# Relative-position attention stage: bias added in place in PSUM, and a new order of its steps

## The edit

The relative stage is built with `in_place=True`: the bias is added to the scores in their PSUM banks, and maximum and subtraction read PSUM; only the subtraction writes E. With that the pair of the scores is released by the subtraction (`scored = sub_ready`) and no longer by the bias add. The places of the stage's steps are replaced; the period in the table stays 9.2.

```diff
     "relative": (9.2, {
-            "QK": 0.0, "V": 1.2, "S0": 4.5, "bias0": 6.9, "max0": 9.0, "sub0": 11.0, "exp0": 15.4, "T0": 14.1,
-            "S1": 8.7, "bias1": 9.9, "max1": 13.1, "sub1": 13.4, "exp1": 17.7, "T1": 17.8, "T0c": 19.2,
-            "T1c": 20.0, "kc": 2.8, "kbd": 11.2, "qc": 3.4, "vc": 4.0, "ZO": 20.6, "z": 25.4, "norm": 24.2,
-            "y": 23.8, "res": 27.3, "sq": 30.2, "var": 27.9, "ln": 31.1, "close": 32.9, "vz": 12.8}),
+            "QK": 0.0, "V": 1.7, "S0": 4.6, "bias0": 7.0, "max0": 10.8, "sub0": 11.7, "exp0": 12.6, "T0": 14.5,
+            "S1": 9.1, "bias1": 12.7, "max1": 14.5, "sub1": 14.6, "exp1": 15.8, "T1": 17.7, "T0c": 16.9,
+            "T1c": 19.5, "kc": 2.0, "kbd": 8.7, "qc": 3.3, "vc": 3.8, "ZO": 21.0, "z": 23.3, "norm": 28.1,
+            "y": 27.0, "res": 30.0, "sq": 29.5, "var": 28.0, "ln": 32.4, "close": 34.5, "vz": 10.0}),
...
             mha(nc, k, "L3_attn", False, "qkv", c(bq="L3_attn_bq", bk="L3_attn_bk", bv="L3_attn_bv"),
-                DH ** -0.5, PLACES["relative"], has_wo=False, bias=d["L3_attn_bias"], early=relative, ahead=(joint,))
+                DH ** -0.5, PLACES["relative"], has_wo=False, bias=d["L3_attn_bias"], early=relative, ahead=(joint,), in_place=True)
```

## The program it belongs to

```python
def _L3_attn_ref(x, Wq, bq, Wk, bk, Wv, bv, rel_emb):
    q, k, v = heads(x @ Wq + bq), heads(x @ Wk + bk), heads(x @ Wv + bv)
    scores = jnp.einsum('bhid,bhjd->bhij', q, k) / jnp.sqrt(jnp.float32(dk))
    bias = rel_emb[:, pos[:, None] - pos[None, :] + (L - 1)]
    attn = jax.nn.softmax(scores + bias[None], axis=-1)
    return jnp.einsum('bhij,bhjd->bhid', attn, v).transpose(0, 2, 1, 3).reshape(B, L, D)
# in the chain: x = _layernorm(x + _L3_attn_ref(x, ...), axis=-1)
```

## The kernel as it stood

| what | value |
| --- | --- |
| time, median of 3 runs | 4904.94 us (4902.16 to 4905.48) |
| the profiled execution: its time, its span | 4904.07 us, 4902.3 us |
| busy share of the span: TensorE matmul, VectorE, ScalarE, GpSimd | 91%, 71%, 63%, 31% |
| first VectorE instruction of the relative stage | at 3670.46 us |
| first VectorE instruction of the stage after it | at 3970.66 us |
| granted TensorE clock from 3700 to 3900 us | 1.00 |

### Its profile

How to read it: one execution, slowest core, us unless ns; L and a number is a source line. 1 busy time by engine, 2 the same in 40 slices (tenths; PEclk the granted TensorE clock), 3 DMA queues, 4 the chain that set the end, 5 groups by cost and what they waited for, 6 DMA issues and landing times. The chain is left out here.

```text
span 4902.3 us, 101317 instructions
## 1 busy us (share of the span) xinstructions
PE 4467.0 (91%) x37623; PEld 2943.4 (60%) x37623; DVE 3459.8 (71%) x5386; ACT 3088.7 (63%) x5449; POOL 1518.5 (31%) x1948
## 2 busy tenths in 40 slices
PE   8999978899968997999999999779979989999888
PEld 6767656557757774444444444456657767777665
DVE  7877777567864336889999995653349966666747
ACT  5766667565664335888888888652247854444356
POOL 3434335114415770000000000037736622222327
PEclk9999989899989998999999999889999999999999
DMA  2000000000021113000000000401130000000110
GB/s 104 2 2 3 2 1 1 1 1 2 2 71 39 53 53 112 1 1 1 1 1 1 1 1 1 127 24 52 53 105 4 2 2 1 2 2 1 56 55 36
DMA packets 124457, 119.54 MB, mean 24 GB/s; under 512 B 19536, under 2 KB 104528, under 8 KB 123216
## 3 DMA queue, kind: packets, MB, share of 16 engines
q1 hardware_dynamic: 106576, 77.38, 5.1%
q0 software_dynamic: 17408, 35.69, 2.5%
HBM read 82.60 MB, written 30.41 MB: 23 GB/s over the span
## 5 line engine op out<-in xcount | busy, mean ns | idle before, releaser
L2263 POOL TENSOR_TENSOR L_xattn_E<-L_xattn_E,L_xattn_rz 128x256 f32<-128x256 f32 x16 | 10.2, 635 | 1268.4 <-DVE L_xattn_rz L2419 1268.4
L1360 POOL DMA_INDIRECT L_ffn_xg<-L_ffn_xrows,L_ffn_take x272 | 263.2, 968 | 314.0 <-DVE L_ffn_take L1644 231.8
L1420 PEld LDWEIGHTS L_ffn_ps<-L_ffn_down,L_ffn_mT 128*128 128x128 f32 x1904 | 247.6, 191 | 105.3 <-issue 78.9
L1366 POOL DMA_INDIRECT L_ffn_yrows<-L_ffn_yo,L_ffn_put x272 | 268.4, 987 | 94.2 <-issue 54.6
L1402 PE MATMUL L_ffn_ps<-L_ffn_up,L_ffn_xT 128*128 x544 | 258.9, 558 | 19.9 <-issue 8.6
L2499 POOL TENSOR_TENSOR L_xattn_E<-L_xattn_E,L_xattn_rz 128x1024 f32<-128x1024 f32 x64 | 123.8, 1934 | 468.8 <-DVE L_xattn_rz L2719 468.8
L1420 PE MATMUL L_ffn_ps<-L_ffn_down,L_ffn_mT 128*128 x1904 | 259.3, 276 | 2.4 <-DVE L_ffn_yo L1666 1.3
L1829 PE MATMUL L_attn_ps<-L_attn_mix,L_attn_wck 128*128 128x512 f32 x512 | 240.6, 592 | 0.0
L1845 PE MATMUL L_attn_ps<-L_attn_rl,L_attn_wcv 128*128 128x512 f32 x512 | 240.6, 592 | 0.0
L1503 ACT ACTIVATE L_ffn_mT<-L_ffn_ps 128x512 f32<-128x512 f32 x136 | 81.2, 597 | 236.3 <-PE L_ffn_ps L1411 236.3
L1655 DVE TENSOR_TENSOR L_ffn_m<-L_ffn_b,L_ffn_ps 128x512 f32<-128x512 f32 x136 | 93.6, 688 | 183.6 <-PE L_ffn_ps L1402 183.6
(11 more groups left out here) (617 smaller groups left out, 13393.1 us busy)
## 6 DMA issues: line engine op xcount, KB each, us to landing
L_ffn_row_hot<-L_ffn_yrows SPq DMA_DIRECT2D x32, 256.0 KB, 2.9
L_ffn_col_hot<-L_ffn_yrows SPq DMA_DIRECT2D x32, 256.0 KB, 3.3
L_ffn_w<-in_L_ffn_e_W SPq DMA_DIRECT2D x32, 256.0 KB, 4.4
L_ffn_xrows<-L_ffn_xtok SPq DMA_DIRECT2D x42, 192.0 KB, 2.1
L_ffn_xg<-L_ffn_xrows,L_ffn_take POOLq DMA_INDIRECT x272, 2.5
L_ffn_yrows<-L_ffn_yo,L_ffn_put POOLq DMA_INDIRECT x272, 2.3
main_x<-in_xT SPq DMA_DIRECT2D x8, 512.0 KB, 7.5
main_ctx<-in_ctxT SPq DMA_DIRECT2D x4, 1024.0 KB, 11.6
```

What stands on the lines that cost most here:

```text
L1360: pool.indirect_dma_start(xg[t % RING][:], None, xrows, bass.IndirectOffsetOnAxis(ap=take[:, t:t + 1], axis=0)) \
L1366: pool.indirect_dma_start(yrows, bass.IndirectOffsetOnAxis(ap=put[:, t:t + 1], axis=0), yo[t % RING][:], None).then_inc(scattered[t % RING ...
L1420: g = pe.matmul(ps[1][:, 3, 0:P], mT[u][0:rows[a], a * P:(a + 1) * P], down[0:rows[a], bass.ds(at + a * P, P)], start=(a == 0), stop=(a == ...
```

## Timing with the edit

The kernel needs nearly the same time, 0.26% less.

| | before | after |
| --- | --- | --- |
| median of 12 runs each | 4903.14 us (4899.02 to 4911.62) | 4891.56 us (4887.88 to 4897.70) |
| ratio after to before, 95% interval | | 0.9974 (0.9966 to 0.9982) |
| span of the profiled execution | 4902.3 us | 4892.9 us |
| relative stage, from its first VectorE instruction to that of the next stage | 3670.46 to 3970.66: 300.2 us | 3674.96 to 3961.34: 286.4 us |
| one tile in the steady part | 8.79 us | 8.32 us |

The kernel became 0.26% faster, about 11.6 us. In the two profiles the stage itself is 13.8 us shorter; the stages ahead of it came out 4.5 us longer in the second profile, which is why the spans differ by only 9.4 us.

A forecast was written before the change was run, and what follows sets the result against it. VectorE was taken to bound the relative stage: 13.4 us saved by the subtraction, less 1.4 and 0.7 us, net 11.3, less 1 to 2 us of new waits; forecast 4894.5 us, range 4888 to 4902 us.

The forecast's parts named there:

- VectorE bounds the stage, so a tile is the sum of its work: Relative stage: VectorE's large groups show almost no idle time ahead, so the net 11.3 us saved should reach the end.
- Reading PSUM saves 64 x 0.210 = 13.4 us: Relative stage's subtraction on VectorE: 1.223 us from PSUM against 1.433 us with both sides in SBUF, 64 times.
- Bias add and maximum grow by 2.1 us: VectorE, relative stage: bias add 0.681 to 0.692 us, 1.4 us in all; maximum 1.209 to 1.220 us, 0.7 us.
- TensorE's gap stands ahead of matmuls that read the spread of K, which should shrink: TensorE's score matmuls wait 7.7 us in 200, about 11 over the stage; GpSimd's 2.79 us spread should shrink.
- The way to a slower time, the score pairs held 2.4 us longer: Pairs held through maximum and subtraction: 0.7 us showing in each of 32 tiles gives about 4916 us; chance of slower 0.05.
- the small one of 0.05 us a tile: Relative stage: a likely new wait from holding the score pairs longer, taking back 1 to 2 us.

## Looking back

### Why the prediction was right in time and wrong in its reason

The time, 4891.56 us, lies in the forecast range of 4888 to 4902 us, and it fell by 11.6 us where 10.4 were forecast. The reason given was that VectorE bounds the stage and that its subtraction gets shorter because it reads PSUM. That is not what made the kernel faster.

**The main cause.** The new order of the steps is what gains. With the new places and the old operands, nothing in place, the kernel took 4890.8 us, against 4907.1 us for the kernel before measured beside it, ratio 0.9965 (0.9951 to 0.9979). That is as fast as the change within the noise, and the stage took 285.7 us against 286.4 us with the change and 300.2 us before. With the operands in place and the old places the kernel took 4930.6 us, 0.49% longer than before.

What the order breaks is a ring of waits through three engines. Before, the second half's scores started at 3802.76; their bias add followed at 3803.92 and the first half's subtraction at 3805.12, until 3806.34. The spread of K on GpSimd, issued at 3805.29, hardly got on until then and ended at 3808.10, 1.76 us later, where it takes 1.89 us in all with no such subtraction beside it. The first half's scores of the next tile, which read it, started at 3808.19; and transposes and the output projection led TensorE without a gap to the next second half's scores at 3811.55. That is 1.16 + 1.20 + 1.22 + 1.76 + 0.09 + 3.36 = 8.79 us, the whole tile. Moving the second bias add alone behind the first subtraction takes bias add and subtraction out of that ring: the spread then took 1.89 us instead of 2.81, the tile 8.40 us and the stage 291.1 us. Which of the other moved steps give the last 4.7 us of the stage was not taken apart.

**VectorE bounds the stage, so a tile is the sum of its work: this step failed.** It rested on VectorE's missing idle time. But 0.45 us of the second subtraction's 1.67 were a wait for GpSimd that the profile counts as busy. With only the second half in place and the old order, that subtraction took 1.22 us, VectorE did 0.45 us less in each tile and was busy for 169.5 of 180 us instead of 177.1, and the tile stayed at 8.79 us, the program at ratio 1.0003 (0.9993 to 1.0012): the time came back as idle time, mostly ahead of the bias add. VectorE was nearly full, but its work was not the bound.

**Reading PSUM saves 64 x 0.210 = 13.4 us: right in size by luck, wrong in what it is worth.** The prediction said that some subtractions are stretched beside GpSimd's work, and so it is: the mean of 1.433 us mixed 1.22 and 1.67 us. Reading PSUM does end the stretch, 1.219 us in place with the old order, but ending it gained nothing as long as the ring stood, and with the new order it was not needed: there, with both inputs in SBUF, the subtractions of the steady part took 1.218 us. The slow ones are those issued while the spread of K runs: leaving out three quarters of the spread brought all to 1.22 us. The copies of V are not the cause: with the second bias add moved alone they start 0.33 us into a subtraction that takes 1.23 us. Leaving out seven of the eight copies changed nothing either (1.67 us, stage 299.7 us), though those seven begin only when the slow subtraction is over. The ring's wait and the stretch both come from the collision of spread and subtractions, which may be why the sum by the stretch came out near the truth; no run shows that the two sizes had to agree.

**Bias add and maximum grow by 2.1 us: not seen in full.** Their means did grow, by 0.012 and 0.011 us, yet the stage in place is only 0.6 us longer than with the same order out of place, in one trace of each.

**TensorE's gap stands ahead of matmuls that read the spread of K, which should shrink: seen, and put in the wrong place.** The gap was taken as room that TensorE needs to follow a shorter VectorE; it was a link of the ring that set the tile. From 3760 to 3940 us TensorE was busy, as the profile counts it, for 170.8 of 180 us before and for all 180.0 after, VectorE for 177.1 and 178.5. So what the change filled is TensorE's idle time, 9.2 us in 20.5 tiles or 0.45 us a tile, close to the 0.47 us gained. That TensorE could follow, and only just, was forecast rightly.

**The way to a slower time, the score pairs held 2.4 us longer: real, and hidden by the new order.** With the old places it cost more than anything gained: TensorE stood idle for 0.89 us a tile ahead of the matmuls of V, the tile took 9.52 us and the program 23.6 us more. The forecast that the new order has slack for it was right: in the changed kernel no such wait is left from 3760 to 3940 us, nor the small one of 0.05 us a tile that was allowed for.

The spread and the subtraction collide as the Trainium skill has it, page "SBUF — State Buffer", section "Who interferes with whom": an instruction of VectorE with two SBUF inputs contends with one of GpSimd that reads SBUF, and whichever starts first makes the other wait. This case's traces agree in both directions: 2.81 us for a spread issued 0.17 us behind such a subtraction against 1.89 us without one, and 1.67 against 1.22 us for a subtraction issued while the spread ran. By the same section of the Trainium skill a VectorE instruction with one SBUF input stays out of it unless it runs in a 2-port mode. The traces agree here too: with only the second half in place, its subtraction from PSUM, issued 0.58 us before the end of a running spread, took 1.22 us.

What stays open is which engine sets the tile after the change: TensorE and VectorE are both nearly full, as the shares above show, and no run made the tile shorter than 8.3 us.

### What to carry to other kernels

An engine with almost no idle time need not be the bound: an instruction that waits for another engine's access counts as busy, so look for one line with two durations (1.22 and 1.67 us here) before taking its mean for a cost, and follow one tile around through all engines. Where VectorE with two SBUF inputs and GpSimd work at the same time, their order is worth trying first: one swapped step gave 0.39 us of 8.79 a tile, while the change of operands alone lost 0.73 us. Releasing a buffer later is only free if the order of the engine that releases it is laid out for that.

### What the runs showed of the hardware

A short piece of GpSimd work loses as much by the collision as a long one. Cut to a quarter, the spread of K took 0.61 us at the stage's start, with no subtraction running, and 1.525 us in the steady part, issued 0.16 us behind a subtraction: 0.92 us more, as the whole spread goes from 1.89 to 2.81 us. In the kernel before, the first of the eight copies of V, beside the slow subtraction, took 1.02 us; in the first stage, where the subtraction reads PSUM, each copy takes 0.23 us.
